# A two-layer transformer kernel on eight cores: GpSimd adds the transform, x is normalised ahead of the feed-forward part, VectorE evicts the cross-attention output, and layer 0's last batch gets its own order

### What is the reference?

```python
# x, ctx: [8, 512, 256] f32
x = x + L0_attn(layernorm(x))        # keys/values compressed 4:1, softmax attention of 16 heads, @ W_out + b_out, real part of a 2-D FFT
x = x + L0_xattn(layernorm(x), ctx)  # each query sees exactly one key, so this is ctx @ (Wv, Wo) and biases
x = x + L0_ffn(layernorm(x))         # int8 fake quantisation:
#   scale = sigmoid(clip) * max|x| / 127 over ALL batches;  xq = clip(round(x / scale), -128, 127) * scale
#   h = silu(xq @ Wg.T) * (xq @ Wu.T), quantised in the same way over all batches; h @ Wd.T
x = x + L1_attn(layernorm(x))        # differential attention
x = x + L1_xattn(layernorm(x), ctx)  # retention
x = x + L1_ffn(layernorm(x))         # fp4 fake quantisation
```

### What was edited?

GpSimd no longer adds x and bias to the evicted output in two passes. It adds the bias to the loaded x ahead of time, in one pass, and VectorE's eviction of the cross-attention output adds that sum (batch 0 gets its bias afterwards). GpSimd then adds the transform of batches 0 to 5; VectorE adds that of batch 6, and that of the own batch straight from PSUM. For batches 0 to 6 ScalarE normalises x in place, so that the peak is one reduction of absolute values in place of two reductions and five small steps; the own batch keeps the earlier way. The quantisation of the first feed-forward part's weights is cut into parts that are spread over more batches. The last batch of the mixing has its own order on TensorE, ScalarE and VectorE: the cross-attention comes early, batch 6's transform follows within the rounds, and the fold of the own batch is made in two halves, one per pair of rounds. In the feed-forward part GpSimd scales and rounds in two passes over all four tiles what VectorE then writes as bf16 in one pass (the first batch is VectorE's alone), GpSimd takes the products of three tiles of six instead of four, the own batch's normalised copy is made in turns 3 and 4, and the loads for layer 1 are cut in three groups, of which the first two are issued ahead of the own batch's reordering.

```diff
...
 
-POOL_TILES = (0, 1, 3, 4)
+POOL_TILES = (0, 2, 4)
...
+WEIGHT_PARTS = (((0, 0), (0, 1), (0, 2)), ((1, 0),), ((1, 1),), ((1, 2),), (), ((2, 0), (2, 1)), ((2, 2),), ())
...
-OWN_LOADS = 16 * (len(OWN_WEIGHTS) + 10)
+MIX_LOADS, CTX_LOADS, OWN_LOADS = 16 * 3, 16 * 3, 16 * 11
...
+        def add_transform(eng, b):
+
+            xr = residual(b)
+            pairs = xr.rearrange("p (u v) d -> p u v d", u=2)
+            a, s = tr[:, 0:2 * NCOS].rearrange("p (v d) -> p v d", v=2), tr[:, 2 * NCOS:].rearrange("p (v d) -> p v d", v=2)
+            eng.wait_ge(cross_in.sem, cross_in.at(b, 2))
+            eng.wait_ge(tr_copied.sem, tr_copied.at(b, 1))
+            for u in range(2):
+                w = pairs[:, u, :, 0:NCOS]
+                eng.tensor_tensor(w, w, a, ALU.add).then_inc(fft_step.sem, 1)
+                w = pairs[:, u, :, NCOS:D]
+                eng.tensor_tensor(w, w, a[:, :, NSIN:0:-1], ALU.add).then_inc(fft_step.sem, 1)
+            for u in range(2):
+                eng.wait_ge(fft_step.sem, fft_step.at(b, 2 * u + 2))
+                w = pairs[:, u, :, 1:NCOS - 1]
+                eng.tensor_tensor(w, w, s, (ALU.subtract, ALU.add)[u]).then_inc(fft_step.sem, 1)
+                w = pairs[:, u, :, NCOS:D]
+                eng.tensor_tensor(w, w, s[:, :, ::-1], (ALU.add, ALU.subtract)[u]).then_inc(fft_step.sem, 1)
 
         block = ctx.enter_context(nc.Block())
...
 
             def add_bias(b):
 
-                xr = residual(b)
-                pool.wait_ge(cross_in.sem, cross_in.at(b, 2))
-                pool.wait_ge(res_in[b % 2].sem, 16 * (b // 2 + 1))
-                pool.tensor_tensor(xr, xr, xres[:, b % 2, :, :], ALU.add).then_inc(bias_added.sem, 1)
-                pool.wait_ge(bias_added.sem, bias_added.at(b, 1))
-                if b == 0:
-                    pool.wait_ge(bias_spread.sem, 3)
-                pool.tensor_tensor(xr, xr, x_bias[:, :, :], ALU.add).then_inc(bias_added.sem, 1)
+                if b:
+                    pool.wait_ge(res_in[b % 2].sem, 16 * (b // 2 + 1))
+                else:
+                    pool.wait_ge(cross_in.sem, cross_in.at(0, 2))
+                pool.wait_ge(bias_spread.sem, 3)
+                xr = xres[:, b % 2, :, :] if b else residual(0)
...
                 mask(b, 1)
                 if b + 3 < B:
                     root(b + 3, 0, aggr, eps_done, rstd_done)
-                if b:
-                    add_bias(b - 1)
                 mask(b, 2)
-                if b >= 2:
+                if 2 <= b < B - 1:
                     root(b - 2, 1, aggr2, eps2_done, rstd2_done)
                 mask(b, 3)
-            add_bias(B - 1)
-            for b in (B - 2, B - 1):
+                if b + 1 < B:
+                    add_bias(b + 1)
+                if b == 1:
+                    add_bias(0)
+                    pool.wait_ge(first_biased.sem, 1)
+                if 0 < b < B - 1:
+                    add_transform(pool, b - 1)
+            for b in (B - 3, B - 2, B - 1):
                 root(b, 1, aggr2, eps2_done, rstd2_done)
...
-            def cross(b, i):
-
-                act.wait_ge(xa_done.sem, xa_done.at(b, i + 1))
-                act.activation(residual(b)[:, 2 * i:2 * i + 2, :], TA[:, :].rearrange("p (t n) -> p t n", t=2), ACT.Copy)\
-                   .then_inc(cross_in.sem, 1)
-
...
+            def renormalise(b):
+
+                act.wait_ge(shift2_done.sem, shift2_done.at(b, 1))
+                for t in range(TT):
+                    last = act.activation(residual(b)[:, t, :], residual(b)[:, t, :], ACT.Identity, bias=shift2[:, t:t + 1],
+                                          scale=rstd[:, 1, t:t + 1])
+                last.then_inc(renorm_done.sem, 1)
 
...
                 exponentials(b, 2)
-                cross(b, 0)
+                if b == B - 1:
+                    copy_z(b - 1)
                 exponentials(b, 3)
-                if b:
+                if 0 < b < B - 1:
                     copy_z(b - 1)
                 if b + 2 < B:
                     columns(b + 2)
-                else:
-                    copy_weight(b - (B - 2))
+                elif b == B - 2:
+                    copy_weight(0)
                 if b:
                     copy_transform(b - 1)
-                cross(b, 1)
+                if b == B - 1:
+                    copy_weight(1)
+                if 2 <= b < B - 1:
+                    renormalise(b - 2)
                 if b + 1 < B:
                     last_weights(b + 1)
             copy_weight(2)
             copy_z(B - 1)
-            copy_transform(B - 1)
+            renormalise(B - 3)
+            renormalise(B - 2)
 
         @block.tensor
         def _(pe):
...
+            def last_batch(b):
+
+                turn_maxima(b)
+                move_last(b)
+                scores(b, 0)
+                pe.wait_ge(cross_in.sem, cross_in.at(b - 1, 2))
+                cross(b, 0)
+                scores(b, 1)
+                cross(b, 1)
+                values(b, 0)
+                scores(b, 2)
+                pe.wait_ge(cross_in.sem, cross_in.at(b, 2))
+                project_z(b - 1)
+                values(b, 1)
+                scores(b, 3)
+                pe.wait_ge(tr_copied.sem, tr_copied.at(b - 2, 1))
+                transform(b - 1)
+                turn_weight(1)
+                values(b, 2)
+                values(b, 3)
+                pe.wait_ge(pt_done.sem, pt_done.at(b, 8))
+                turn_weight(2)
+                pe.wait_ge(w_copied.sem, 2)
+                project_z(b)
+                pe.wait_ge(tr_copied.sem, tr_copied.at(b - 1, 1))
+                transform(b)
+
+            for b in range(B - 1):
...
-            turn_weight(2)
-            pe.wait_ge(cross_in.sem, cross_in.at(B - 1, 2))
-            project_z(B - 1)
-            pe.wait_ge(tr_copied.sem, tr_copied.at(B - 2, 1))
-            transform(B - 1)
+            last_batch(B - 1)
...
+            def cross(b, i):
+
+                dve.wait_ge(xa_done.sem, xa_done.at(b, i + 1))
+                if b:
+                    dve.wait_ge(res_biased.sem, res_biased.at(b - 1, 1))
+                else:
+                    dve.wait_ge(res_in[0].sem, 16)
+                pair = slice(2 * i, 2 * i + 2)
+                dve.tensor_tensor(residual(b)[:, pair, :], (TB if b == B - 1 and i else TA)[:, :].rearrange("p (t n) -> p t n", t=2),
+                                  xres[:, b % 2, pair, :], ALU.add).then_inc(cross_in.sem, 1)
...
+            def add_own_transform():
+
+                pairs = residual(OWN).rearrange("p (u v) d -> p u v d", u=2)
+                a, s = KV[:, 0:2 * NCOS].rearrange("p (v d) -> p v d", v=2), KV[:, 2 * NCOS:].rearrange("p (v d) -> p v d", v=2)
+                dve.wait_ge(cross_in.sem, cross_in.at(OWN, 2))
...
+            def next_shift(b):
+
                 dve.wait_ge(rstd2_done.sem, rstd2_done.at(b, 1))
                 dve.wait_ge(aggr2.sem, aggr2.at(b, TT))
+                if b:
+                    dve.wait_ge(renorm_done.sem, renorm_done.at(b - 1, 1))
+                dve.scalar_tensor_tensor(shift2[:, :], mv[:, 1, :, 0], -1.0, rstd[:, 1, :], ALU.mult, ALU.mult).then_inc(shift2_done.sem, 1)
+
...
+                dve.wait_ge(renorm_done.sem, renorm_done.at(b, 1))
+                dve.tensor_reduce(high[:, :], residual(b).rearrange("p t n -> p (t n)"), AX.X, ALU.max, apply_absolute_value=True)\
+                   .then_inc(extreme.sem, 1)
+                dve.wait_ge(extreme.sem, extreme.at(b, 1))
+                dve.tensor_tensor(peak[:, 0:1], peak[:, 0:1], high[:, :], ALU.max).then_inc(kept.sem, 1)
...
+            def last_batch(b):
+
+                turn_n(b - 1, 3)
+                weigh_last(b)
+                divide(b - 1, 1)
+                turn_o(b - 1, 1)
+                turn_n(b, 0)
+                fold(b - 1)
+                cross(b, 0)
+                cross(b, 1)
+                turn_n(b, 1)
+                divide(b, 0)
+                turn_o(b, 0)
+                end_transform(b - 2)
+                turn_n(b, 2)
+                fold(b, slice(0, 1), 0, 2)
+                next_moments(b - 2)
+                turn_n(b, 3)
+                divide(b, 1)
+                turn_o(b, 1)
+                fold(b, slice(1, 2), 1, 2)
+                add_transform(dve, b - 1)
+                end_transform(b - 1)
+                next_shift(b - 2)
+                next_moments(b - 1)
+                next_peak(b - 3)
+                next_shift(b - 1)
+                next_peak(b - 2)
+                add_own_transform()
+                end_transform(b)
+                next_moments(b)
+                own_extremes()
+                next_peak(b - 1)
+                own_peak()
+
...
-                    quantise_weight(0)
-                if b >= 2:
-                    add_transform(b - 2)
+                for n, part in WEIGHT_PARTS[b]:
+                    quantise_weight(n, part)
                 if more:
```

(134 more changed lines are left out.)

128 lines of the change are left out of this document (67 added, 61 removed).

### What does the profiler show before the change?

One profiled execution on the slowest core, in us unless ns is written; L12 is line 12 of the kernel. 1 busy time (PEld: TensorE's weight loads), 2 busy tenths in 40 slices (PEclk: granted clock), 3 DMA queues, 4 the chain that ended last, 5 costly groups with the idle time before them and its releaser, 6 DMA issues. The chain is left out here.

```text
span 650.6 us, 9453 instructions; the slowest of 8 cores (645.7 to 650.6 us)
## 1 busy us (share of the span) xinstructions
PE 510.9 (79%) x3512; PEld 278.6 (43%) x3512; DVE 482.6 (74%) x958; ACT 242.4 (37%) x390; POOL 244.3 (38%) x230
## 2 busy tenths in 40 slices
PE   3989998987899899999465165988568789872895
PEld 3444544635346364646134122434233334442563
DVE  4167668886968969696989858688757989874672
ACT  3215244352343526344422055787420156101111
POOL 3004135170371706254633167476220054422341
PEclk9999999999799999999777568998759899987898
DMA  8612003031020101001000078100000000000000
GB/s 246 215 34 77 2 1 98 1 88 55 1 98 1 65 2 31 35 2 66 0 2 0 0 178 256 42 1 1 2 0 1 0 2 2 0 2 0 0 1 32
DMA packets 16003, 26.65 MB, mean 41 GB/s; under 512 B 3877, under 2 KB 10062, under 8 KB 15830
## 3 DMA queue, kind: packets, MB, share of 16 engines
q1 hardware_dynamic: 15958, 26.05, 13.1%
HBM read 24.98 MB, written 1.33 MB: 40 GB/s over the span
## 5 line engine op out<-in xcount | busy, mean ns | idle before, releaser
L474 POOL TENSOR_SCALAR_AFFINE_SELECT pt<-pt 128x1024 f32<-128x1024 f32 x64 | 71.4, 1138 | 158.8 <-ACT pt L561 158.6
L561 ACT ACTIVATE pt<-psum 128x1024 f32<-128x1024 f32 x64 | 62.1, 1022 | 55.8 <-PE psum L734 55.8
L1003 DVE TENSOR_REDUCE top<-psum 128x8 f32<-128x264 f32 (+3 forms) x64 | 50.2, 826 | 36.6 <-PE psum L705 36.4
L668 PE MATMUL psum<-wckv,xt 128*128 128x512 f32 x128 | 66.7, 658 | 0.8 <-ACT xt L533 0.8
L758 PE MATMUL psum<-pt,v 128*32 128x512 f32 x256 | 35.8, 633 | 20.0 <-POOL pt L474 10.5
L1408 POOL TENSOR_TENSOR h<-up,gate 128x512 f32<-128x512 f32 x32 | 40.8, 1293 | 18.1 <-ACT up L1573 12.2
L668 PEld LDWEIGHTS psum<-wckv,xt 128*128 128x128 f32 x128 | 37.9, 313 | 19.7 <-issue 10.2
L1567 ACT ACTIVATE gate<-psum,sw 128x512 f32<-128x512 f32 (+1 forms) x48 | 33.1, 692 | 18.1 <-PE psum L1530 13.5
L732 PE MATMUL psum<-qt,kpad 32*128 32x512 f32 x256 | 37.8, 660 | 2.1 <-ACT pt L561 2.1
L1883 POOL TENSOR_SCALAR_AFFINE_SELECT d_pt<-d_pt 128x512 f32<-128x512 f32 x16 | 15.7, 1006 | 52.5 <-ACT d_pt L1927 52.5
L1033 DVE STREAM_TRANSPOSE nt<-psum 128x512 f32<-128x512 f32 x32 | 22.6, 706 | 15.2 <-PE psum L758 15.2
(11 more groups left out here) (353 smaller groups left out, 1107.4 us busy)
## 6 DMA issues: line engine op xcount, KB each, us to landing
xin<-in_x SPq DMA_DIRECT2D x8, 512.0 KB, 6.3
ctx_t<-in_ctx_t SPq DMA_DIRECT2D x8, 512.0 KB, 5.8
xres<-in_x_mirrored SPq DMA_DIRECT2D x8, 512.0 KB, 4.9
rot<-in_rot SPq DMA_DIRECT2D x1, 1024.0 KB, 12.6
raw_weight<-in_l0f_down SPq DMA_DIRECT2D x1, 704.0 KB, 8.4
f_raw<-in_l1f_down SPq DMA_DIRECT2D x1, 704.0 KB, 10.1
raw_weight<-in_l0f_gate SPq DMA_DIRECT2D x1, 640.0 KB, 8.0
raw_weight<-in_l0f_up SPq DMA_DIRECT2D x1, 640.0 KB, 4.8
```

Source lines behind the costliest of these rows:

```text
L474: pool.affine_select(out=p, in_=p, pattern=[[0, 2], [1, S]], compare_op=ALU.is_ge, fill=0.0, base=1, channel_multiplier=-CF).then_inc(mask ...
L561: act.activation(pt[:, n % 2, 2 * i:2 * i + 2, :], quad[:, 2 * i:2 * i + 2, :], ACT.Exp, scale=D ** -0.5)\
L668: last = pe.matmul(KV[:, :], xt[:, k, i:i + CF * (NC - 1) + 1:CF], wckv[:, i, k, :], start=i == 0 and k == 0, stop=i == CF - 1 and k == KT ...
L1003: last = dve.tensor_reduce(top[:, t, :, 2 * f:2 * f + 2], quad[:, :, OFF[t]:OFF[t] + 2 * nk].rearrange("p r (e k) -> p r e k", e=2), AX.X, ...
```

### How long did it take before?

| | us |
|---|---|
| median of 3 runs | 655.52 (652.18 to 657.09) |
| the profiled execution's own time | 652.33 |
| its span, slowest core (all cores 645.7 to 650.6) | 650.6 |
| PE busy | 510.9 (79%) |
| DVE busy | 482.6 (74%) |
| ACT busy | 242.4 (37%) |
| POOL busy | 244.3 (38%) |
| mean granted TensorE clock of a core | 0.904 to 0.915 |

### Did it help?

Change in run time: +0.67%.

The changed kernel takes 659.79 us (median of 12 runs) against 655.56 us before: 1.0067 of the time before, with an interval of 1.0047 to 1.0087. It is slower by 0.7%. Some executions of every kernel here run at a lower granted clock on some cores and take longer; the ratios leave them out. The profiled execution took 658.53 us, its slowest core 656.7 us. In this execution VectorE is busy for 435.6 us, 47 us less than before, and GpSimd for 281.6 us, 37 us more.

What follows compares the result with a forecast made beforehand. TensorE was taken as the limit in the mixing's middle batches, VectorE in its last. Gains of 10 us (last turn), 4 us (middle) and 6 us (feed-forward) sum to 20 us: 635.5 us, range 622 to 649.

Steps and rivals of the forecast that it cites:

- The feed-forward part: Feed-forward part: 6 us less, from loads issued first, no first GpSimd scaling, and one fewer ScalarE copy per batch.
- the two waits that would go: Feed-forward part: TensorE's 6.2 us for layer 1's loads and VectorE's 2.6 us for GpSimd's first scaling disappear.
- The strongest rival: Feed-forward part, follow-up's rival: the products' split is the loss; split alone gives 100 us or more, kernel 664 to 668.
- The last turn: Last batch of the mixing, VectorE the limit: 10 us less, 7 to 9 before the last turned values, net 3 behind.
- the 7 to 9 us taken off VectorE's path up to the last turned values: Last batch: GpSimd's stretching passes and batch 5's transform, 9 us on VectorE, leave its way: 7 to 9 us less.
- The term behind it: Behind the last turned values: fold 5 us in place of 10, transforms, moments and peaks about 2 longer; net 3 less.
- The middle turns: Middle batches of the mixing: VectorE loses about 4 us per batch, but TensorE limits; only 4 us less over seven batches.
- one stretch at full clock: Middle batches of layer 0's mixing: TensorE is the limit, 36.0 us busy of 40, VectorE at 31.9.
- The stretching of VectorE by GpSimd: VectorE's 0.41 us add takes 2.56 beside GpSimd's; GpSimd would hold VectorE up 7.2 us per batch in place of 4.8.
- The feared way to a slower time: Middle batches: GpSimd's eight adds delay masks, stretch maxima, 3 to 4 us a batch; 663 us; slower by over 1% 0.08.

### Why was the prediction wrong?

The prediction was 635.5 us, 20 us faster: 10 us from the last turn of the mixing, 4 us from its middle turns, 6 us from the feed-forward part. The kernel became 0.7% slower (1.0047 to 1.0087). The main cause is GpSimd's two scaling passes in the feed-forward part, 3.71 and 3.64 us per batch for 1024 columns: with them moved to VectorE and nothing else altered, the kernel takes 0.972 of the time before (0.966 to 0.977), 637.73 us in the profiled execution, and the part falls from 104.7 to 86.4 us. That this comes near 635.5 us is chance: its last turn is still 2.4 us longer than before and its middle turns gain 11.3 us.

- **The feed-forward part: predicted 6 us less, measured 12.4 us more (92.3 to 104.7 us).** This step failed because the sum left GpSimd's new work out. It counted the two waits that would go (6.2 us for the loads, 2.6 us for the first batch's scaling), and both went, but a wait of 7.7 us for the second batch's scaling came. It put no price on the two passes that GpSimd got for all four tiles. With them GpSimd has 7.4 us of passes per batch (seven batches) and 4.0 us of products (eight), 83 us in all, and so it became the limit of the part: it was busy for 88.3 us of 104.7, and ScalarE's SiLU waited 29.1 us (4.5 before) and VectorE's maxima 26.9 us (3.2 before) for its products, which stand behind these passes. The strongest rival, that VectorE's three products in place of two held TensorE, falls: this split alone, on the kernel before, takes 0.997 of the time (0.994 to 1.000), and with the split kept and only the passes moved the part takes 86.4 us.
- **What makes these passes long.** With the clipping left out, the pass that multiplies and adds constants takes 1.05 us where max and an addition took 3.64 us, and the one that multiplies by a value per partition takes 2.84 us where it took 3.71 us with a min. The part is then 81.9 us long, with both passes still on GpSimd. VectorE did the same pair in 0.85 and 0.77 us for the first batch. The Trainium skill's GPSIMD Engine Reference, section 4.1 "Engine selection", calls one-input work on GpSimd "roughly line-rate"; the 1.05 us, near VectorE's 0.77, agrees with that, the 2.84, 3.64 and 3.71 us do not, and the measurement decides.
- **The last turn: predicted 10 us less, measured 5.0 us more (60.3 to 65.3 us; 6 us by the medians of the cores).** The step that failed is the 7 to 9 us taken off VectorE's path up to the last turned values: on core 6 that stretch grew from 33.8 to 41.1 us. The term behind it, 3 us less for the fold, the transforms and the peaks, was near (26.5 to 24.2 us), though its fold of 10 us before takes 7.2 us in the trace and 1.8 us, not 5, after. That VectorE's path sets this turn was right of the old order and wrong of the new one. VectorE's busy time fell from 54.6 to 38.1 us, and it then stood idle for 8.0, 6.5 and 7.1 us for values. The new order made another path: TensorE waited 5.2 us for VectorE's eviction of the cross-attention ahead of batch 6's projection, and did that projection, ahead of the second values and the fourth scores; and ScalarE's copy for that transform stood ahead of the fourth exponentials and waited, 12.9 us in all and 2.7 us after the fourth scores were there, for two small steps of VectorE. With the third and fourth round ahead of that transform the turn takes 59.4 us and the kernel 0.995 of the time before (0.993 to 0.998). Work pulled ahead in an engine's program puts its own waits in front of all that stands behind it; I had counted VectorE's queue alone.
- **The middle turns: predicted 4 us less, measured 11.3 us less (263.2 to 251.9 us; 13.7 us by the medians).** The direction was right and the term too small. I took one stretch at full clock with TensorE busy for 36.0 of 40 us as the picture of all turns. The trace before also has a turn of 43.5 us, in which TensorE waited 5.6 us behind a weight's quantisation and went on at a lower clock (its next four matmuls took 3.80 us, the same four 2.11 us a turn later), and turns of 38.2 us with waits for masks. In the changed kernel all seven take 35.5 to 36.5 us. Which part of the change does it was not isolated. Spreading the weights alone on the kernel before made it slower, 1.022 (1.018 to 1.026), and moving GpSimd's adds behind the masks alone too, 1.016 (1.012 to 1.019). That both work only once VectorE is rid of the transform, or of the small steps for the peak between its maxima, is argued from these two and not shown: the changed kernel with either back on VectorE was not tried.
- **The stretching of VectorE by GpSimd was read rightly.** An add of 0.41 us took 2.56 us beside GpSimd's add. GpSimd's adds were sized well: eight adds of 254 or 258 columns take 0.68 us each, 5.4 us per batch where I had put 4.8 us, and the bias 2.35 us. But no mask was late for them: TensorE's waits for masks, 9.6 us before, are gone. And the maxima beside them were not stretched: the largest reduction, from PSUM, takes 1.24 us with GpSimd's adds beside it and 1.23 us without them; of the steps behind, one of 0.20 us takes 0.69 us. The Trainium skill's GPSIMD Engine Reference, section 8 "Key points", names contention with VectorE instructions of two inputs from SBUF or in a two-port mode; the trace agrees for the first, 0.41 to 2.56 us for an add of two inputs. Six one-input passes over a weight grew from 1.67 to 5.81 us beside GpSimd's adds; that they run in such a mode is shown by no row here.
- **The feared way to a slower time did not come.** It was that GpSimd's adds would delay masks and maxima in the middle turns and cost 3 to 4 us a batch; those turns became shorter. The kernel became slower in two other stages, which the prediction had down as gains. That the 659.79 us lie near the 663 us named for this way is chance.

### What carries over to other kernels?

Price every operation that moves to another engine before counting the waits that it removes, and add up what that engine then has per batch; a pass that is short on VectorE (0.8 us) can be four times as long on GpSimd (3.6 us), and the operation in it decides. The nearest row is not enough for that: the trace before had no such pass of this size on GpSimd, and its adds, 2.41 us for 1024 columns, would have put the pair at 4.8 us in place of 7.4 and GpSimd at 71 us for the part (an estimate from these rows), well under its 92 us. An operation that has no row is measured first. When work is pulled forward in an engine's order, list for each engine what the pulled piece waits for and what now stands behind it, and not only the path of the engine that was the limit. A part of a change that works in the whole can lose by itself, where it lands on another engine's busy stretch.

### What did the runs show of the hardware that was not expected?

On GpSimd, for 128x1024 f32 in SBUF, with two operations or one in a pass (durations on GpSimd are rough in a profile; for the first four rows the starts of consecutive instructions agree with them to 0.1 us):

| pass | us |
|---|---|
| multiply and add, constants | 1.05 |
| max and add, constants | 3.64 |
| multiply by a value per partition | 2.84 |
| the same and min with a constant | 3.71 |
| add of two full operands | 2.35 to 2.51 |
| subtract or multiply, second operand one value per row, broadcast | 1.90 |

The one-input passes that quantise a weight on VectorE are stretched too, six of them from 1.67 to 5.81 us, with GpSimd's two adds beside them. VectorE's reductions of scores from PSUM are not. In the changed kernel, VectorE on core 3 in the first turn, with GpSimd idle, then on core 6 in the seventh, with GpSimd's adds beside it, and one of these adds:

```profile
82.88 1.23 DVE L1066 TENSOR_REDUCE top<-psum 128x8 f32<-128x1032 f32 x1 [0.21 <-PE psum L745]
...
296.83 1.24 DVE L1066 TENSOR_REDUCE top<-psum 128x8 f32<-128x1032 f32 x1 [0.21 <-PE psum L745]
...
296.86 0.68 POOL L381 TENSOR_TENSOR x<-x,tr 128x254 f32<-128x254 f32 x1
```
